# Mixture-of-experts kernel: router and expert layers in one block, and a last segment that prepares no next one

## The chip, the cores and the metric

One Trainium2 chip, one core. The metric is the device time of one execution in microseconds, the median of three runs.

## The reference

The kernel computes a stack of layers on x of shape (2, 256, 32, 32), that is 2 batches of 1024 tokens with 256 channels: three attention layers, then a router with 8 expert layers, another attention and a small table-like layer. The change touches the router and the experts alone:

```
keys = x @ gate_Wk.T + gate_bk
scores = jnp.einsum('bsd,ed->bse', keys, expert_queries) * D ** (-0.5)
probs = jax.nn.softmax(scores, axis=-1)
_, idx = jax.lax.top_k(probs, K)
mask = jax.nn.one_hot(idx, E, dtype=probs.dtype).sum(-2)
gated = probs * mask
gated = gated / (gated.sum(-1, keepdims=True) + 1e-09)
eo = jax.vmap(_expert, in_axes=(None,) + (0,) * 12)(x, Wqkv, bqkv, ...)
return jnp.einsum('ebsd,bse->bsd', eo, gated)
```

Each expert is a transformer layer: eight-head softmax attention over all 1024 tokens of a batch, projection, layer norm, two GELU layers, layer norm. Each token has two experts (K is 2), so an expert's queries and everything behind them are needed only for the tokens that chose it, while its keys and values are needed for all tokens.

## The kernel before, in words

**Order of the stages.** Each stage is a block: every engine runs its own program, and between blocks all engines meet at a barrier. `experts` (L1772) runs `route` (L762) and then `expert_layers` (L1032), which has two blocks: a short one in which VectorE sets constants (L1109 to L1122), and the main one.

**Router.** VectorE normalizes the tokens into `x_tm`; TensorE transposes them into `xt` (which the experts' keys and values are computed from later) and makes the scores in PSUM. VectorE ranks the experts of each token, works out the row in DRAM of each of its two copies (`slots`, L896), and last writes `counts` (L903): for each expert and batch, how many tiles of 128 rows it has, from 1 to 8. GpSimd scatters the tokens to DRAM with 32 indirect DMAs (L822 to L826), all tiles' first choice and then all tiles' second choice, and waits for all.

**Segments.** The experts' work runs in 16 segments, one for each expert and batch, in this order: expert 0 batch 0, expert 0 batch 1, expert 1 batch 0, and so on. An odd segment is one of batch 1. How many rows a segment has is known only at run time, so each engine's program has one body for each batch and count m (`leaf`, L999), eight for each batch. The class `Segments` (L944) writes them: at a body's start the engine reads the count of the following segment from SBUF into a register (`load`, L961), at its end it branches to the body that fits (`choose`, L972). Four of the engines place a prefetch hint for the body of m = 2 at the start of the present one (L1001); TensorE places hints for the right body ahead of its feed-forward (`hint`, L964). The branch that also asks whether another expert follows is L978; where none does it jumps to the end.

A body handles its rows in chunks of 256 (c chunks, the last of them w tiles wide). It first does the attention of the segment, then prepares the following one, then does its own feed-forward part. To prepare (TensorE L1705, VectorE L1369, ScalarE L1466) is: four key products (L1712), of which ScalarE keeps a high part (L1470) and VectorE the low part (L1361); SyncE stacks the parts in SBUF with 24 DMAs (`stack_k`, L1160); value products (L1734); the transposition (L1499) of the first 256 rows, loaded from the scattered rows in DRAM (L1150), their copy to SBUF (L1299), the queries (L1507), their high part (L1424) and low part (L1304) and their 12 stacking DMAs (`stack_q`, L1152, L1157); then the first score products (L1554), laid between the products of the second feed-forward layer, with VectorE's maxima (L1332). Between these, TensorE also does the last sums (L1592), the projection (L1609) and the transposition (L1515) of the segment that is ending. GpSimd adds the output bias (L1222), makes the sums over pairs (L1260) and both layer norms (L1227 to L1236) and writes the results to DRAM (L1252); VectorE adds the second feed-forward bias (L1309) and then the residual (L1316); the last segment's residual comes behind the branch to the end (`last_stats`, L1324).

**The first segment.** `prepare_first` does the same preparation alone. SyncE loads the key and value weights when the main block begins (L1213), waits for a first key product, and then loads the query weights and the token tile, stacks keys and queries, and loads the output weights.

**The last segment.** The body of segment 15 prepares a segment 16. It computes keys, values and queries from expert 0's weights and the rows in DRAM, and first scores; nothing reads them.

**Waits.** `hold` is a wait with a semaphore increment behind it; it costs what a wait costs. SyncE's DMAs are issued in program order, so one that waits holds up all behind it.

## Time and profile before

| what | value |
|---|---|
| median of 3 runs | 2512.38 us (2511.95 to 2521.03) |
| the profiled execution's own time | 2513.0 us |
| its span, first to last instruction | 2511.4 us |
| TensorE busy (matmuls) | 2057.6 us, 82% |
| VectorE busy | 1155.8 us, 46% |
| ScalarE busy | 764.1 us, 30% |
| GpSimd busy | 601.5 us, 24% |
| mean granted TensorE clock | 0.865 of 2.4 GHz |

How to read it: the profile is of one execution. Times in the timeline are microseconds from the first instruction. PE is TensorE's matmul, PEld its weight load, DVE VectorE, ACT ScalarE, POOL GpSimd; a q behind an engine means its instruction queue, and SPq is SyncE's, which issues most DMAs. An entry names engine, line, operation, what is written <- what is read, the shapes, and how many instructions are merged in it (xN); in brackets stands how long the engine was idle before it and what ended that. "issue" there means that the engine waited for nothing that the profile shows: branches, register work and the fetching of code fall under it. The granted clock is a share of 2.4 GHz; 0.50 is 1.2 GHz. One fp32 matmul appears as more than one record, so counts of records are not counts of instructions in the source.

### The profile page before, as it was taken

The numbers are of one execution on the slowest core, as the hardware profiler recorded it, in microseconds if no ns is written. First come the engines' busy times: TensorE is split into PE (matmuls) and PEld (weight loads), VectorE is DVE, ScalarE is ACT, GpSimd is POOL, SyncE is SP. The second block draws the span as 40 slices with busy tenths as digits, with TensorE's granted clock in tenths as the row PEclk, the third lists the DMA queues.
The fourth block names the chain that finished last, engine by engine and source line by source line (L and its number), as shares of the span: only waits on it lengthen the run. The fifth ranks groups of instructions, "written<-read, shape, count | busy, mean of one in ns | idle before, by whom it ended". The sixth has DMA issues, their size and how long they took to land. (4 is left out here: it accounts for less than half of the span.)

```text
span 2511.4 us, 35474 instructions
## 1 busy us (share of the span) xinstructions
PE 2057.6 (82%) x12042; PEld 1335.1 (53%) x12043; DVE 1155.8 (46%) x2085; ACT 764.1 (30%) x1438; POOL 601.5 (24%) x607
## 2 busy tenths in 40 slices
PE   7997574269979989989998997889899988781968
PEld 4543243136555755655666665556556656551753
DVE  4434675244366354444635434354544343434453
ACT  1211210033334344333434332243443343220302
POOL 0000211311333153313323231132433132215000
PEclk9997796579899999898989977899997987785989
DMA  7000000333330302232321223323112313333000
GB/s 318 1 0 6 23 0 20 95 90 79 73 82 14 83 28 56 74 81 58 90 59 46 57 76 79 87 63 79 28 43 65 103 48 85 79 88 93 1 10 34
DMA packets 98205, 156.87 MB, mean 62 GB/s; under 512 B 20481, under 2 KB 50209, under 8 KB 95841
## 3 DMA queue, kind: packets, MB, share of 16 engines
q1 hardware_dynamic: 92976, 138.84, 21.1%
q0 software_dynamic: 4912, 14.42, 1.7%
q8 instruction: 124, 2.03, 0.4%
q14 instruction: 193, 1.57, 0.2%
HBM read 51.75 MB, written 29.10 MB: 32 GB/s over the span
## 5 line engine op out<-in xcount | busy, mean ns | idle before, releaser
L1332 DVE TENSOR_REDUCE moe_mx<-moe_banks 128x1 f32<-128x1024 f32 x348 | 415.6, 1219 | 311.9 <-PE moe_banks L1554 283.6
L1464 ACT ACTIVATE moe_prob<-moe_banks 128x512 f32<-128x512 f32 (+1 forms) x736 | 374.3, 531 | 365.7 <-PE moe_banks L1577 350.6
L1577 PE MATMUL moe_banks<-moe_qs,moe_ks 98*128 98x256 f32 (+1 forms) x1472 | 342.5, 339 | 57.5 <-ACT moe_prob L1464 38.9
L1577 PEld LDWEIGHTS moe_banks<-moe_qs,moe_ks 98*128 98x128 f32 x1472 | 266.6, 222 | 195.7 <-ACT moe_prob L1464 101.8
L1554 PE MATMUL moe_banks<-moe_ks,moe_qs 96*128 96x512 f32 x696 | 293.2, 508 | 66.0 <-DMA moe_qs<-moe_qlo 39.4
L1260 POOL TENSOR_TENSOR moe_acc<-moe_prob 128x512 f32<-128x512 f32 (+1 forms) x184 | 202.6, 1123 | 544.9 <-ACT moe_prob L1464 540.7
L1587 PE MATMUL moe_banks<-moe_prob,moe_val 128*32 128x256 f32 (+1 forms) x2944 | 239.8, 403 | 1.1
L1554 PEld LDWEIGHTS moe_banks<-moe_ks,moe_qs 96*128 96x128 f32 x696 | 128.9, 215 | 160.1 <-DVE moe_mx L1332 60.8
L1712 PE MATMUL moe_banks<-experts_xt,moe_wkv 128*128 128x512 f32 x272 | 136.4, 638 | 63.9 <-DMA moe_bv<-in_moe_bv 63.9
L1361 DVE SCALAR_TENSOR_TENSOR moe_klo<-moe_banks,moe_bk,moe_khi 128x512 fp32r<-128x512 f32 x68 | 51.0, 751 | 265.5 <-ACT moe_khi L1470 265.1
L1523 PE MATMUL moe_banks<-moe_w,moe_ht 128*128 128x256 f32 x624 | 163.5, 390 | 0.0
L1538 PE MATMUL moe_banks<-moe_x1t,moe_w 128*128 128x256 f32 (+1 forms) x736 | 146.0, 352 | 14.4 <-ACT moe_x1t L1428 14.1
L1342 DVE RECIPROCAL moe_rden<-moe_banks 128x256 f32<-128x256 f32 (+1 forms) x46 | 69.5, 1510 | 160.4 <-PE moe_banks L1592 160.4
L1538 PEld LDWEIGHTS moe_banks<-moe_x1t,moe_w 128*128 128x128 f32 x736 | 118.7, 189 | 42.2 <-issue 20.1
L1523 PEld LDWEIGHTS moe_banks<-moe_w,moe_ht 128*128 128x128 f32 x624 | 121.8, 197 | 21.7
L1444 ACT ACTIVATE moe_ht<-moe_banks,moe_bf 128x256 f32<-128x256 f32 (+1 forms) x184 | 81.1, 441 | 147.7 <-PE moe_banks L1538 145.4
L1734 PE MATMUL moe_banks<-moe_wkv,experts_xt 128*128 128x256 f32 x544 | 125.8, 379 | 0.0
L1227 POOL TENSOR_SCALAR moe_small<-moe_mv 128x2 f32<-128x2 f32 (+1 forms) x46 | 10.6, 229 | 464.8 <-DVE moe_mv L1355 332.0
L1470 ACT ACTIVATE moe_khi<-moe_banks,moe_bk 128x512 fp32r<-128x512 f32 x68 | 46.7, 687 | 235.8 <-PE moe_banks L1712 235.8
L1712 PEld LDWEIGHTS moe_banks<-experts_xt,moe_wkv 128*128 128x128 f32 x272 | 52.2, 202 | 121.9 <-issue 121.0
L1734 PEld LDWEIGHTS moe_banks<-moe_wkv,experts_xt 128*128 128x128 f32 x544 | 100.8, 190 | 19.6 <-issue 8.1
L1232 POOL TENSOR_SCALAR moe_x<-moe_y,moe_mv,moe_small 128x256 f32<-128x256 f32 x85 | 103.4, 1221 | 10.0 <-POOL moe_small L1229 10.0
(370 smaller groups left out, 2611.3 us busy)
## 6 DMA issues: line engine op xcount, KB each, us to landing
moe_ks<-moe_khi SPq DMA_DIRECT2D x272, 128.0 KB, 2.4
moe_ks<-moe_klo SPq DMA_DIRECT2D x136, 128.0 KB, 2.4
slots<-early_zeros SPq DMA_DIRECT2D x16, 1024.0 KB, 25.0
moe_w<-in_moe_w SPq DMA_DIRECT2D x16, 1024.0 KB, 6.5
moe_qs<-moe_qhi SPq DMA_DIRECT2D x192, 64.0 KB, 2.0
moe_xq<-slots SPq DMA_DIRECT2D x24, 256.0 KB, 2.9
moe_qs<-moe_qlo SPq DMA_DIRECT2D x96, 64.0 KB, 2.0
slots<-moe_x POOLq DMA_DIRECT2D x23, 256.0 KB, 3.0
```

The lines of the kernel that those rows point to most:

```text
L1232: pool.tensor_scalar(out[:, t], y[:, t], mv[:, t, 0:1], rs[:, t:t + 1], ALU.subtract, ALU.mult).then_inc(step, QT // w)
L1260: pool.tensor_tensor(acc[:, x, :, 0:w * P], prob[:, 0, x, :, 0:w * P], prob[:, 1, x, :, 0:w * P], ALU.add).then_inc(acc_ready, 1)
L1332: v.tensor_reduce(mx[:, h % 2, t:t + 1], ps[:, 2 * t:2 * t + 2, :].rearrange("p a n -> p (a n)"), AX, ALU.max)\
L1444: a.activation(ht[:, k, 0:cols], ps[:, 4 + k % 2, 0:cols], ACT.Gelu, bias=bf1[:, k:k + 1]).then_inc(h_ready, 1)
L1464: a.activation(prob[:, i % 2, x, :, 0:w * P], ps[:, 4 + x % 2, :].rearrange("p (c n) -> p c n", n=QB)[:, :, 0:w * P], ACT.Exp, scale=SCALE ...
L1523: mm = pe.matmul(ps[:, 7, t * C:(t + 1) * C], ht[:, k, t * P:(t + 1) * P], w2[:, k], start=(k == 0), stop=(k == FC - 1))
L1538: mm = pe.matmul(ps[:, 4 + f % 2, 0:mine * P], w1[:, k, f * P:(f + 1) * P], x1t[:, j % 2, k, 0:mine * P], start=(k == 0), stop=(k == CC - 1))
L1554: mm = pe.matmul(ps[:, 2 * t + a, :], qs[0:KR, j % 2, h, t * P:(t + 1) * P], ks[0:KR, h, a * BANK:(a + 1) * BANK], start=True, stop=True)
L1577: mm = pe.matmul(ps[:, 4 + x % 2, c * QB:c * QB + w * P], ks[:, HG * g + x, (2 * i + c) * P:(2 * i + c + 1) * P], qs[:, j % 2, HG * g + x, ...
L1587: pe.matmul(ps[DH * x:DH * (x + 1), 6 + g, 0:w * P], val[:, k, h * DH:(h + 1) * DH], prob[:, i % 2, x, c, 0:w * P], start=(k == 0), stop=F ...
L1712: mm = pe.matmul(ps[:, i, :], wkv[:, k, o * P:(o + 1) * P], xt[:, k, b * N + h * BANK:b * N + (h + 1) * BANK], start=(k == 0), stop=(k == ...
L1734: mm = pe.matmul(ps[:, 4 + i, (t % 2) * C:(t % 2 + 1) * C], xt[:, k, b * N + t * P:b * N + (t + 1) * P], wkv[:, k, C:2 * C], start=(k == 0 ...
```

## The change

- The router's block and the experts' block become one. `route` no longer opens a block; it returns each engine's program, and `expert_layers` calls it at the head of the same engine's program. The barriers between them are gone, and semaphores stand in: `counts_ready` (counts written), `scattered[0]` and `scattered[1]` (rows of batch 0 and of batch 1 are in DRAM).
- GpSimd scatters batch 0's rows first, both choices of each tile, then batch 1's.
- The block that set constants is gone. VectorE sets them behind the router; the eight copies of ones into the keys' stack (`ones_rows`) come between the first and the second value part of the first preparation.
- SyncE issues all weights of the first segment at once behind the router's two loads, then stacks keys, and then waits for `scattered[0]` before it loads the token tile and stacks queries.
- In the first preparation TensorE makes all key and value products before it waits for the token tile. Its fourth key product waits until VectorE has read the router's counts from the same PSUM bank.
- A body is cut in two: `attend`, and then `proceed` (prepare the next, feed-forward, norms). For batch 1 a branch stands between them: to `more`, right behind it, where the count of the next segment is now read, or, in the last expert, to `end`, in which only the own segment's last sums, projection, feed-forward and norms are done.
- Buffers in SBUF are laid out in another order, so that what is written early lies outside of the router's buffers.

```diff
 def route(nc, d, mem):
-            for i in range(2):
-                for t in range(NT):
+            for t in (b * TPB + t for b in range(B) for t in range(TPB)):
+                for i in range(2):
                     pool.indirect_dma_start(mem["slots_dram"][:, :], ...,
-                                            x_tm[:, t], None).then_inc(scattered, 16)
-            pool.wait_ge(scattered, 16 * 2 * NT)
+                                            x_tm[:, t], None).then_inc(scattered[t // TPB], 16)
+            for b in range(B):
+                pool.wait_ge(scattered[b], 16 * 2 * TPB)
...
+        programs = {"sync": sync, "gpsimd": gpsimd, "vector": vector, "scalar": scalar, "tensor": tensor}
+        return programs, {"scattered": scattered, "counts_ready": counts_ready, "counts_read": lambda pe: pe.wait_ge(dve, read["counts"])}

 class Segments: run
                 with self.body(f"leaf{b}_{m}"):
-                    e = eng.snap(self.expert, min_val=0, max_val=E - 1)
-                    s, last = eng.snap(self.done), eng.snap(self.last_i)
-                    self.load(bass.ds(e * B + (b + 1), 1))
-                    leaf(e, b, c, w, s, last)
-                    eng.reg_add(self.last_i, self.done, c - 1)
-                    eng.reg_add(self.done, self.done, c)
-                    if b == B - 1:
-                        eng.reg_add(self.expert, self.expert, 1)
-                    self.choose(f"after{b}_{m}", 1 - b, self.near, f"{name}_rest{1 - b}", (self.expert, E) if b == B - 1 else None)
+                    e, s = state()
+                    if b == 0:
+                        self.load(bass.ds(e * B + 1, 1))
+                    attend(e, b, c, w, s, eng.snap(self.last_i))
+                    if b == B - 1:
+                        eng.br_lt(self.expert, E - 1, on_true=f"{name}_more{m}", on_false=f"{name}_end{m}")
+                    else:
+                        self.finish(e, b, c, w, s, m, proceed)
+                if b == B - 1:
+                    with self.body(f"more{m}"):
+                        e, s = state()
+                        self.load(bass.ds(e * B + B, 1))
+                        self.finish(e, b, c, w, s, m, proceed)
...
+        for m, c, w in sizes:
+            with self.body(f"end{m}"):
+                s = eng.snap(self.done)
+                end(E - 1, B - 1, c, w, s)
+                self.count(c)
+                eng.br(f"{name}_over")

 def expert_layers: SyncE
             def prepare_first():
-                hold(sp, k_done, 1, held_sp)
                 q_weights(0)
+                out_weights(0)
+                stack_k(0)
+                hold(sp, scattered[0], 16 * 2 * TPB, held_sp)
                 load_x(0, 0, 0)
-                stack_k(0)
                 stack_q(0, 0)
-                out_weights(0)
+                hold(sp, counts_ready, 1, held_sp)
 VectorE
+            routing["vector"](v)
+            v.wait_ge(counts_ready, 1)
+            v.memset(power[:, 0:QT], -0.5).then_inc(const_ready, 1)
...
                 keep_values(seg, 0)
+                if c == 0:
+                    ones_rows()
+                    for i in range(1, 4):
+                        keep_values(seg, i)
+                    keep_x(0, s)
+                    q_low(0, s)
+                    for h in range(HG):
+                        maximum(0, s, h)
+                    return
...
+            def end(e, b, c, w, s):
+                mix(c - 1, s, 1, w)
+                first_norm(c - 1, s, w)
+                add_bf2(0, s, width_of(0, c, w))
+                later_stats(c, w, s)
 ScalarE
+            routing["scalar"](a)
+            a.wait_ge(counts_ready, 1)
 TensorE
                 for i in range(KU):
+                    if c == 0 and i == KU - 1:
+                        routed["counts_read"](pe)
...
+                if c == 0:
+                    pe.wait_ge(klo_ready, KU)
+                    turn_x(0, s)
+                    pe.wait_ge(wq_in, 32)
+                    queries(0, s)
...
+            def end(e, b, c, w, s):
+                for step in last_sums(c - 1, s, 1, w):
+                    step()
+                project(c - 1, s, w)
+                turn_x1(0, s, c, width_of(0, c, w))
+                feed_forward(e, c, w, s, lambda: pe.wait_ge(o_read, s + c + 1), lambda: [])
```

## Rows read from the trace of the kernel before

**Rows 1.** Windows: length, busy of PE, PEld, DVE, ACT, POOL, then clock, DMA share, GB/s

```profile
430.00:445.00 15.00, 0.00 (x0) 0.00 (x0) 0.00 (x0) 0.00 (x0) 11.41 (x12) 0.50 0.30 105
...
493.00:509.00 16.00, 11.95 (x51) 8.94 (x49) 6.47 (x10) 2.51 (x6) 0.00 (x0) 0.96 0.82 192
...
900.00:905.00 5.00, 3.92 (x10) 3.21 (x11) 0.69 (x1) 2.61 (x5) 0.08 (x1) 0.50 0.17 59
```

**Rows 2.** Timeline from the scatters to the experts' first score product: start, us, engine, line

```profile
428.71 1.22 POOL L824 DMA_INDIRECT slots<-route_x_tm,all_slots  x1 [44.18 <-DVE all_slots L896]
...
429.41 0.17 DVE L903 CAST experts_counts<-route_counts_f 128x16 int32<-128x16 f32 x1
...
447.96 0.96 POOL L824 DMA_INDIRECT slots<-route_x_tm,all_slots  x1 [0.30 <-issue]
...
475.92 4.93 DVE L1118 CAST moe_ks<-all_ones 2x1024 fp32r<-2x1024 f32 x8
...
486.80 9.08 PE L1712 MATMUL moe_banks<-experts_xt,moe_wkv 128*128 128x512 f32 x16 [63.92 <-DMA moe_bv<-in_moe_bv]
...
493.26 5.24 SPq L1168 DMA_DIRECT2D moe_ks<-moe_khi  x8
...
497.44 0.60 PE L1499 MATMUL moe_banks<-all_ident,moe_xq 128*128 128x128 f32 x4
...
498.25 0.68 DVE L1299 COPY moe_xqt<-moe_banks 128x512 f32<-128x512 f32 x1
...
503.26 0.84 ACT L1424 ACTIVATE moe_qhi<-moe_banks,moe_bq 128x256 fp32r<-128x256 f32 x2 [6.66 <-PE moe_banks L1507]
...
504.14 0.88 DVE L1304 SCALAR_TENSOR_TENSOR moe_qlo<-moe_banks,moe_bq,moe_qhi 128x256 fp32r<-128x256 f32 x2 [1.91 <-ACT moe_qhi L1424]
...
509.54 1.20 SPq L1157 DMA_DIRECT2D moe_qs<-moe_qhi  x2
...
514.84 2.05 PE L1554 MATMUL moe_banks<-moe_ks,moe_qs 96*128 96x512 f32 x4 [9.89 <-DMA moe_qs<-moe_qlo]
```

**Rows 3.** DMA issues of 425:475 and 482:530: count, KB, us to landing

```profile
slots<-route_x_tm,all_slots POOLq DMA_INDIRECT x32, 2.4
...
moe_xq<-slots SPq DMA_DIRECT2D x1, 256.0 KB, 3.2
```

**Rows 4.** Timeline: query products of segment 3, after a pause of TensorE

```profile
901.08 3.78 PE L1507 MATMUL moe_banks<-moe_xqt,moe_wq 128*128 128x256 f32 x8 [6.47 <-DVE moe_xqt L1299]
```

**Rows 5.** Lines L978 and L962 on TensorE's sequencer: duration in ns, min/median/max

```profile
L978 PEldq COMPARE_BRANCH  x8: 80/91/3865, 697.8 to 2254.0; - x8
...
L962 PEldq TENSOR_LOAD <-experts_counts x17: 303/308/500, 524.0 to 2175.0; - x17
```

**Rows 6.** Timeline of the last segment, from the end of its attention

```profile
2215.40 3.22 PE L1712 MATMUL moe_banks<-experts_xt,moe_wkv 128*128 128x512 f32 x4
...
2218.55 0.64 PE L1592 MATMUL moe_banks<-moe_prob,all_ones 128*32 128x128 f32 x16
...
2229.25 0.73 POOL L1236 TENSOR_TENSOR moe_x<-moe_x,moe_be 128x256 f32<-128x256 f32 x1 [0.18 <-POOL moe_x L1234]
...
2232.59 0.38 PE L1515 MATMUL moe_banks<-all_ident,moe_x 128*128 128x128 f32 x2
...
2235.77 4.64 PE L1538 MATMUL moe_banks<-moe_x1t,moe_w 128*128 128x128 f32 x32 [1.07 <-ACT moe_x1t L1428]
...
2254.19 0.42 DVE L1309 TENSOR_TENSOR moe_zb<-moe_banks,moe_bf 128x256 f32<-128x256 f32 x1
...
2261.04 0.69 DVE L1316 TENSOR_TENSOR moe_y<-moe_zb,moe_x 128x512 f32<-128x512 f32 x1 [3.77 <-issue]
```

**Rows 7.** Line L1839, the gathers of the next stage, and a window of it

```profile
L1839 POOL DMA_INDIRECT l3a_rows<-slots,all_slots x32: 942/946/1124, 2275.3 to 2314.6; - x32
...
2305.00:2315.00 10.00, 3.39 (x12) 2.03 (x12) 8.72 (x28) 0.69 (x2) 7.56 (x9) 0.50 0.34 99
```

**Rows 8.** TensorE's waits, 480:2275: total us, times, longest

```profile
PE moe_banks L1569 <- issue: 24.4, 10, 10.2
```

More of the change, by code:

```diff
@@ L987, in choose, with run @@
             self.eng.br(otherwise)
-    def run(self, prepare_first, leaf):
+    def run(self, prepare_first, attend, proceed, end):
         eng, name = self.eng, self.name
@@ L1181, in leaf @@
                     hold(sp, y_ready, s + 1, held_sp)
+                    for half in scattered:
+                        hold(sp, half, 16 * 2 * TPB, held_sp)
                     ff_weights(e)
@@ L1214, in _ @@
             segments = Segments(sp, "sp", counts)
-            s, last = segments.run(prepare_first, leaf)
+            s, last = segments.run(prepare_first, attend, proceed, lambda e, b, c, w, s: None)
+            hold(sp, wkv_in, 48 * (E + 1), held_sp)
             hold(sp, ys_out, 16 * s, held_sp)
@@ L1291, in _ @@
             pool.reg_mov(last_row, 0)
-            s, last = Segments(pool, "pool", counts).run(prepare_first, leaf)
+            s, last = Segments(pool, "pool", counts).run(prepare_first, attend, proceed, end)
             last_second_norm(s, last)
@@ L1414, in leaf, with proceed @@
                     add_bf2(j + 1, s, width_of(j + 1, c, w))
[L1416 removed]
+            def proceed(e, b, c, w, s):
+                prepare(e * B + b + 1, s + c, c, w, s)
+                later_stats(c, w, s)
[3 more added lines that the diff above has]
+                add_bf2(0, s, width_of(0, c, w))
+                later_stats(c, w, s)
+            s, last = Segments(v, "dve", counts).run(lambda: prepare(0, 0, 0, QT, 0), attend, proceed, end)
             last_stats(s, last)
```

131 lines of the change are left out of this document (71 added, 60 removed).

## The prediction

> **What bounds the kernel now.** TensorE is busy 82% of the span by the table above, but what this change touches are two stretches where it is idle. I read the windows first, then the timeline of each stretch, then the queue's own instructions.
>
> Between router and experts TensorE, VectorE and ScalarE do nothing from 430 to 445 us, and its clock is granted at 0.50, the 1.2 GHz level [rows 1]. The reader is to see one chain [rows 2]: GpSimd starts 32 scatters at 428.71, though the counts are written by 429.41 + 0.17 = 429.58; a barrier; VectorE sets constants in a block of its own (the eight copies into the keys' stack are 4.93 us of it); a barrier; only then is the first weight loaded, and the first key product starts at 486.80 after 63.92 us idle. The key stack begins at 493.26, the query stack at 509.54, and the first score product runs at 514.84. At the other end the last segment computes keys, values, queries and scores that nobody reads.
>
> **Start of the experts.** The weights for keys, queries and output are now issued behind the router's two loads, long before use and into queues that are then empty, so they cost nothing. Key products depend on the router's transposed tokens and weights alone, so they run while VectorE finishes the router; only ScalarE's high parts wait for the counts at 429.58. VectorE first sets its constants. I allow 3 us, so the key stack starts at 432.5 at the latest; it takes 509.54 - 493.26 = 16.3 us of SyncE's queue [rows 2] and ends by 449. What remains on the path is the scatter of the first half, whose 16 scatters now come first. The sixteenth starts at 447.96 and takes 0.96, so 448.92. Landing adds 2.4 (scatter), then issue 0.4 and landing 3.2 for the token tile [rows 3]: 454.9.
> From there, in order [rows 2]:
> - transposes, 0.60 in a busy stretch, taken double as TensorE has been idle: 1.2;
> - copy to SBUF 0.68;
> - query products 3.78, the price at clock 0.50 [rows 1, 4];
> - high parts 0.84, low parts 0.88;
> - some 0.2 from engine to engine, five times: 1.0.
>
> That is 8.4, so 463.3. From the first query DMA to the first score product is 514.84 - 509.54 = 5.3: 468.6. Before it was 514.84, so 46.2 us are gained. One subtraction: the scatters hold the DMA engines 0.30 and the key stack 0.82 [rows 1]; together 1.12, an excess of at most 0.12 x 16.3 = 2 us. I take 1. Start: **45**. Bounds: 49 (queries at the fast level, no excess) and 38 (the constants' copies delaying scatters by 4.93, and the excess in full, counted once more for the query stack).
>
> What is cheap only because something hides it: VectorE's eight copies now lie between key and value work and would end at about 441, 14 us before the token tile. GpSimd is held by its scatters until about 472 (sixteen more at 1.28 from 448.92, and the landing) and adds the first bias then; its first work for the attention comes after the score products of four heads, which begin at 468.6, the jump and the first exponentials. SyncE's feed-forward weights wait for all scatters; it gets there at about 471, so it loses 1 us or so, and the weights are first used a whole attention later. The thinnest of these covers is GpSimd's.
>
> **Between segments.** After every odd segment's attention each engine now compares and branches to a block that lies right behind it, and reads the next count there and not at the segment's start. The same comparison with an adjacent target is in the trace: on TensorE's queue a median of 91 ns, and 3865 ns for the one that jumps far [rows 5]. Reading a count is 0.31 [rows 5] plus about as much register work, by my estimate. This is moved, and in the new place nothing hides it on TensorE: seven segments times 0.1 to 0.9. Bounds 0 and 6.5; I take **-2**, since the old place was idle for part of it too. The other engines have long waits before their next work here. The added waits on SyncE (both scatters at each even segment, one ahead of the odd segment's tile) are for values long reached.
>
> **The end.** All times from [rows 6]. Attention ends at 2215.4. TensorE now jumps far, 3.87 [rows 5], so the last sums start at 2219.3 instead of 2218.55, and at the slow level they take about 1.1 for 0.64. That is 1.2 late, but reciprocal and product on VectorE then have no key part ahead of them, and the projection no key units. I take the two as equal, so that the normed rows are there when they were, at 2229.25 + 0.73 = 2230. The transposition, which stood at 2232.59 behind values and queries, then runs at once (0.38, twice that at the slow level), and its copy on ScalarE has neither query parts nor a table load in its way: feed-forward starts at 2231.6 for 2235.77, 4.2 earlier. From there to VectorE's reading of the result took 2254.19 - 2235.77 = 18.4, with waits for query DMAs and 16 score products in between. Alone it is 4.64 for the first layer and as much for the second (half as many products of twice the columns), 9.3, plus 1.8 for the first products at the slow level: 11.1. So VectorE reads at 2242.7, 11.5 earlier. After that came two maxima and 3.77 of jump, 6.85 in all; I keep 4.2 of it (jump and GELU side by side), 2.6 won. End: **14**. Bounds 6 (all of the feed-forward at the slow level, 18.6) and 18 (no jump).
>
> **Sum.** 45 - 2 + 14 = 57. The profiled execution took 2513.0 us (span 2511.4), so 2456.0; against the median of 2512.38 that is 2455.4.
>
> **A page against a row.** GpSimd's indirect DMAs run beside a busy VectorE elsewhere: in the gathers of the next stage VectorE is busy 8.72 of 10 us, and each gather takes 942 to 1124 ns, median 946 [rows 7]. So I charge no delay. The Trainium skill, "SBUF — State Buffer", in its warning that DVE blocks DMA, says that while VectorE runs a copy in a two-port mode GpSimd can't write descriptors. By that rule the eight copies (4.93 us, float to float32r in SBUF) would push the sixteenth scatter back by their length, and the sum would be 52. These copies are not among those seen beside the gathers, so it is the first rival.
>
> **Rivals.**
> 1. *The scatters are slowed by VectorE's new work beside them.* For: up to 429 us VectorE's work and the scatters never overlapped before, and the copies are another form than what runs beside the gathers. Against: [rows 7]. Price 4.93 for the copies alone [rows 2], 9 with memsets and the key parts: 2460 to 2464. Chance 0.14.
> 2. *The first tile still waits for all 32 scatters* (the split in halves doesn't take effect). (447.96 - 428.71) / 15 = 1.28 each, sixteen more: +20.5, so 2476. Nothing in the diff speaks for it, as each half has its own semaphore. Chance 0.05.
> 3. *The branch inside odd segments leaves what TensorE's sequencer has at hand.* Seven times 3.87 [rows 5] is 27: 2481. Against: the same comparison cost 0.09 in the median, the target being next to it. The Trainium skill, "Runtime: NRT & Kernel Launch", § Instruction fetch mechanics, says that only a taken branch out of the two-page window stalls; by that rule, the trace agrees. Chance 0.08.
> 4. *Slower: the new branch also spoils the prefetch that was hinted for the next segment.* Place: the start of every segment behind an odd one. The longest such gap on TensorE is 10.2 us [rows 8]; seven are 71, more than the 59 gained: 2525. It decides from 59 / 7 = 8.4 us each. Against: TensorE marks its hint behind the new branch. Chance 0.03.
>
> No effect at all: 0.02.
>
> **How the numbers follow.** Forecast 0.68, 2455. Best case 49 + 18 - 0 = 67: 2445. Worst case 38 + 6 - 6.5 = 37.5: 2475. Rival 1 lies within; rivals 3 and 4 and no effect, 0.13 in all, lie outside, and rival 2 at the edge. Some 0.5% (12.5 us) is what a measurement of this kernel can tell from no change: faster 0.95 (forecast and rivals 1 to 3), same 0.02, slower 0.03.
>
> **What would show it.** Right: key products begin before 430 us, a first token load near 452, the first score product at 467 to 471, and all the next segments shifted by one amount that shrinks by no more than 6 us to the last one; no product of keys after 2160 us; some 32 us from the last attention product to the second norm's sum, where it was 2261.0 - 2215.4 = 45.6. Wrong: scatters further apart than 1.3 us while VectorE copies (rival 1); the token load after 470 (2); a gap of 4 us on TensorE ahead of the key products of odd segments (3); gaps of 8 and more at segment starts (4). If the first score product comes at 468 and the time is still above 2475, the loss is between segments.

## The result and the profile after

| | before | changed |
|---|---|---|
| median, us (lowest to highest) | 2512.16 (2503.24 to 2521.03), 4 runs | 2441.23 (2437.06 to 2448.96), 4 runs |
| profiled execution: time, span, clock | 2513.0, 2511.4, 0.865 | 2448.96, 2447.3, 0.865 |

The ratio is 0.9721 with the 95% interval 0.9679 to 0.9764: 71 us less, with an interval from 59 to 81, where 57 were forecast and the range ended at 67. Between the two profiled executions it is 64.1. Two more measurements of the changed kernel, in rounds with the kernel before on the same chip, gave 0.9689 (0.9641 to 0.9736) and 0.9708 (0.9661 to 0.9755).

**The start.** Timeline of the changed kernel, the rows that answer to [rows 2]; the scatter of 448.35 is the sixteenth.

```profile
428.56 1.22 POOL L822 DMA_INDIRECT slots<-route_x_tm,all_slots  x1 [43.57 <-DVE all_slots L895]
...
435.64 5.26 DVE L1332 CAST moe_ks<-all_ones 2x1024 fp32r<-2x1024 f32 x8
...
448.35 0.96 POOL L822 DMA_INDIRECT slots<-route_x_tm,all_slots  x1 [0.30 <-issue]
...
452.39 0.40 SPq L1157 DMA_DIRECT2D moe_xq<-slots  x1
...
455.57 1.09 PE L1564 MATMUL moe_banks<-all_ident,moe_xq 128*128 128x128 f32 x4 [17.50 <-DMA moe_xq<-slots]
456.69 0.69 DVE L1337 COPY moe_xqt<-moe_banks 128x512 f32<-128x512 f32 x1 [13.88 <-PE moe_banks L1564]
457.53 3.75 PE L1572 MATMUL moe_banks<-moe_xqt,moe_wq 128*128 128x256 f32 x8 [0.88 <-DVE moe_xqt L1337]
461.32 0.84 ACT L1485 ACTIVATE moe_qhi<-moe_banks,moe_bq 128x256 fp32r<-128x256 f32 x2 [29.43 <-PE moe_banks L1572]
462.19 0.88 DVE L1342 SCALAR_TENSOR_TENSOR moe_qlo<-moe_banks,moe_bq,moe_qhi 128x256 fp32r<-128x256 f32 x2 [4.81 <-ACT moe_qhi L1485]
463.18 1.21 SPq L1164 DMA_DIRECT2D moe_qs<-moe_qhi  x2
...
469.12 1.19 PE L1619 MATMUL moe_banks<-moe_ks,moe_qs 96*128 96x512 f32 x2 [7.83 <-DMA moe_qs<-moe_qlo]
...
489.04 1.09 PE L1634 MATMUL moe_banks<-all_ident,moe_mpad 128*98 128x128 f32 x4 [9.40 <-issue]
```

The chain is the forecast one: sixteenth scatter, token tile, transposes, copy, queries at the slow level, high and low parts, query stack, score product at 469.12 instead of 514.84. The last row is new for the reader: the first transposition of maxima, the start of the first segment's attention, follows a jump that left TensorE idle for 9.40 us. In the kernel before it stood at 532.68, behind 7.66.

**The end.** Timeline of the changed kernel, which answers to [rows 6]:

```profile
2170.74 1.08 PE L1657 MATMUL moe_banks<-moe_prob,all_ones 128*32 128x128 f32 x16 [3.74 <-issue]
2171.87 0.96 DVE L1380 RECIPROCAL moe_rden<-moe_banks 128x128 f32<-128x128 f32 x1 [15.22 <-PE moe_banks L1657]
2173.21 2.07 PE L1674 MATMUL moe_banks<-moe_wo,moe_ctxt 128*128 128x256 f32 x4 [1.39 <-DVE moe_ctxt L1382]
...
2180.34 0.72 POOL L1252 TENSOR_TENSOR moe_x<-moe_x,moe_be 128x256 f32<-128x256 f32 x1 [0.18 <-POOL moe_x L1250]
2181.11 0.69 PE L1580 MATMUL moe_banks<-all_ident,moe_x 128*128 128x128 f32 x2 [5.83 <-POOL moe_x L1252]
2182.58 6.20 PE L1603 MATMUL moe_banks<-moe_x1t,moe_w 128*128 128x128 f32 x32 [0.78 <-ACT moe_x1t L1489]
2188.62 3.62 PE L1588 MATMUL moe_banks<-moe_w,moe_ht 128*128 128x256 f32 x16
2192.28 0.42 DVE L1347 TENSOR_TENSOR moe_zb<-moe_banks,moe_bf 128x256 f32<-128x256 f32 x1 [15.67 <-PE moe_banks L1588]
2195.67 0.69 DVE L1354 TENSOR_TENSOR moe_y<-moe_zb,moe_x 128x512 f32<-128x512 f32 x1 [2.97 <-issue]
...
2205.21 0.81 POOL L1268 DMA_DIRECT2D slots<-moe_x  x1 [0.78 <-POOL moe_x L1252]
...
2211.62 1.08 POOL L1920 DMA_INDIRECT l3a_rows<-slots,all_slots  x1 [5.60 <-POOLq L1063]
```

No key product, query or score is left in it, and TensorE's two feed-forward layers follow each other without a pause. The second norm's sum (L1354) comes 28.7 us behind the last attention product, 45.6 before.

**Where the time went.** I cut both traces at five instructions: the product that counts the router's choices, the first transposition of maxima of the first and of the last segment, the last attention product with values, and the first gather of the next stage. In brackets stand the microseconds of that stretch at 1.2 GHz, which are its length times 2 times (1 less its mean granted clock), summed from the clock's own records.

```
                     to count    to first att.  to last att.    to values    to gather    to the end
before              422.0 (105)  110.6 ( 94)   1643.3 (340)   39.5 (28)   59.8 (22)   236.1 (86)
changed             421.9 (105)   67.1 ( 50)   1638.6 (360)   39.4 (27)   44.6 (31)   235.7 (89)
changed, 2nd trace  423.2 (114)   67.2 ( 47)   1622.0 (301)   39.1 (29)   44.0 (34)   234.7 (91)
changed, 3rd trace  425.4 (124)   67.9 ( 47)   1633.7 (334)   39.3 (28)   43.6 (37)   236.0 (86)
```

The start gives 43.5, the end 15.2. The middle, which holds the starts of 15 of the 16 segments, needs care, since the clock differs from one execution to the next. The first segment of the middle in two traces of the same changed kernel, as windows (length, busy time of PE, PEld, DVE, ACT and POOL, granted clock, DMA share, GB/s), shows it; first the first trace:

```profile
489.04:576.30 87.26, 81.91 (x473) 53.76 (x474) 33.65 (x49) 30.27 (x54) 17.19 (x15) 0.83 0.24 57
```

and then the second:

```profile
490.44:569.58 79.14, 73.43 (x473) 48.82 (x474) 34.38 (x49) 30.14 (x54) 17.15 (x15) 0.96 0.27 63
```

The work is the same, but the first has 28.9 us at 1.2 GHz and the second 7.0: 8.1 us more for 21.9 us of slow clock, 0.37 each. A fit over the 15 segments of the 14 traces of this study gives the same 0.37. With it the middle can be put at equal clock (its length less 0.37 times its slow microseconds): **1516.3 before; 1504.3, 1509.9 and 1509.1 in the three traces of the changed kernel**. The middle is 6 to 12 us shorter, 8.5 in the mean, where I had forecast 2 longer. The slope is not exact: fitted to the whole middles of the nine traces listed below that read the count late, it is 0.30, and the three kernels that read it early are then 9, 6 and 5 us above the line.

### The profile page after: what moved, and what is told of

Its sections match the earlier page's. It is cut to its first block and busy times, and to the rows that moved or that the text cites. A ratio compares the mean times of both kernels' runs of the same rounds, so it can differ in the third digit from the quotient of the medians.

```text
span 2447.3 us, 35269 instructions
## 1 busy us (share of the span) xinstructions
PE 2048.1 (84%) x11966; PEld 1330.2 (54%) x11967; DVE 1142.0 (47%) x2058; ACT 760.6 (31%) x1432; POOL 601.2 (25%) x606
## 5 line engine op out<-in xcount | busy, mean ns | idle before, releaser
L1370 DVE TENSOR_REDUCE moe_mx<-moe_banks 128x1 f32<-128x1024 f32 x340 | 406.3, 1219 | 290.6 <-PE moe_banks L1619 279.9
L1642 PE MATMUL moe_banks<-moe_qs,moe_ks 98*128 98x256 f32 (+1 forms) x1472 | 348.0, 343 | 52.2 <-ACT moe_prob L1525 39.6
L1380 DVE RECIPROCAL moe_rden<-moe_banks 128x256 f32<-128x256 f32 (+1 forms) x46 | 69.5, 1510 | 177.3 <-PE moe_banks L1657 177.3
L1779 PE MATMUL moe_banks<-experts_xt,moe_wkv 128*128 128x512 f32 x256 | 124.8, 623 | 0.0
L1801 PE MATMUL moe_banks<-moe_wkv,experts_xt 128*128 128x256 f32 x512 | 118.1, 379 | 0.0
L1657 PE MATMUL moe_banks<-moe_prob,all_ones 128*32 128x256 f32 (+1 forms) x1472 | 102.9, 371 | 3.7 <-issue 3.7
L1801 PEld LDWEIGHTS moe_banks<-moe_wkv,experts_xt 128*128 128x128 f32 x512 | 94.9, 190 | 18.5 <-issue 7.7
L1652 PEld LDWEIGHTS moe_banks<-moe_prob,moe_val 128*32 128x32 f32 x2944 | 67.9, 118 | 57.2 <-ACT moe_prob L1525 11.8
```

The costliest lines, as they stand in the source:

```text
L1370: v.tensor_reduce(mx[:, h % 2, t:t + 1], ps[:, 2 * t:2 * t + 2, :].rearrange("p a n -> p (a n)"), AX, ALU.max)\
L1642: mm = pe.matmul(ps[:, 4 + x % 2, c * QB:c * QB + w * P], ks[:, HG * g + x, (2 * i + c) * P:(2 * i + c + 1) * P], qs[:, j % 2, HG * g + x, ...
L1652: pe.matmul(ps[DH * x:DH * (x + 1), 6 + g, 0:w * P], val[:, k, h * DH:(h + 1) * DH], prob[:, i % 2, x, c, 0:w * P], start=(k == 0), stop=F ...
L1657: mm = pe.matmul(ps[DH * x:DH * (x + 1), 6 + g, QB:QB + w * P], ones[:, 0:DH], prob[:, i % 2, x, c, 0:w * P], start=False, stop=(i == CP - ...
L1779: mm = pe.matmul(ps[:, i, :], wkv[:, k, o * P:(o + 1) * P], xt[:, k, b * N + h * BANK:b * N + (h + 1) * BANK], start=(k == 0), stop=(k == ...
L1801: mm = pe.matmul(ps[:, 4 + i, (t % 2) * C:(t % 2 + 1) * C], xt[:, k, b * N + t * P:b * N + (t + 1) * P], wkv[:, k, C:2 * C], start=(k == 0 ...
```

## The experiments

The kernels ran in three groups, each on one chip with 11 runs of the kernel before beside them: medians of 2518.3, 2518.4 and 2521.0 us, single runs from 2496 to 2544. Most of that spread goes with the clock: in these 33 runs the time rises by 0.35 us with each microsecond at 1.2 GHz, and of a standard deviation of 10.8 us that leaves 2.6. The ratios below are those measured, with their 95% intervals; where two savings are given, the smaller follows from the ratio and the larger from the medians. "middle" is the stretch from the first to the last attention at equal clock.

**after_again** and **after_third** are the changed kernel once more.

> The changed kernel once more, for a ratio from more rounds. If the 71 us between the medians (forecast 57) are real, the median lies 67 to 75 us under that of the kernel before on this chip. If part of them was the luck of how TensorE's clock was granted in a few runs, it lies 57 to 64 us under it.

> The changed kernel a third time, beside the others on the same chip: 1508 to 1514 us from first to last attention at equal clock.

The ratios are 0.9689 and 0.9708, the medians 2434.5 of 6 runs and 2447.1 of 4. Both intervals (to 0.9736 and to 0.9755) end below the forecast's 57 us (a ratio of 0.977), so the extra is no luck of four runs. The first saving is larger than the 67 to 75 us expected, 78 by the ratio and 84 between the medians; the second is 74. The third trace's middle, 1509.1, is within what was expected.

**join_only**: the joined block without the cut body. The bodies `more` and `end` go too, and `choose` asks for another expert as in the kernel before.

```diff
-                    if b == 0:
-                        self.load(bass.ds(e * B + 1, 1))
+                    self.load(bass.ds(e * B + (b + 1), 1))
                     attend(e, b, c, w, s, eng.snap(self.last_i))
-                    if b == B - 1:
-                        eng.br_lt(self.expert, E - 1, on_true=f"{name}_more{m}", on_false=f"{name}_end{m}")
-                    else:
-                        self.finish(e, b, c, w, s, m, proceed)
...
+                    self.finish(e, b, c, w, s, m, proceed)
```

> The router and the experts in one block as in the changed kernel, but no branch inside the odd segments, the next count read at their start as before, and the last segment prepares a following one as before. Theory (the start gives 45, the rest of the 71 comes from the segments' new shape and from the end): first score product near 469, last attention's end 44 to 46 us earlier than in the kernel before, the same shift at every segment start within 2 us, time 45 us under before. Rival 1 (joining itself gives the extra, for instance because the bodies lie elsewhere in the code): 50 us or more under before, and the shift grows from segment to segment. Rival 2 (the clock's phases): the shift wanders up and down by 5 us or more along the segments with the granted clock.

The ratio is 0.9835 (0.9778 to 0.9893), the median 2469.4: 41 to 49 us less. The first score product stands at 468.3, the stretch from the count to the first attention takes 67.7 us, the middle 1514.4. So joining gives 42.9 at the start, and 2 in the middle, which one trace doesn't tell from nothing, and the stretch from the last values to the gather is 61.1, 1.3 longer than before. The shift did not stay within 2 us along the segments: it grew by 8.0, of which 6 are the 16 us less at the slow level in this trace.

**end_only**: blocks, barriers and constants as before, the cut body and the short end as in the changed kernel. The diff is the reverse of the change's for the router's programs, the constants, SyncE's `prepare_first` and the first preparation.

> Router and experts in blocks of their own with barriers and the constants' block between them as before; the branch in the odd segments, the moved load and the short last segment of the changed kernel. Theory: the end gives 17 (last attention to second norm's sum in 28.7 us for 45.6) and the segments' new shape 5 to 9, together 22 to 26 under before. My forecast as it stood: 14 less 2, so 12 under before. Rival (the end gives more than the 17 in later stages): time more than 17 us under before though the next stage's gathers start only 17 earlier.

The ratio is 0.9890 (0.9837 to 0.9942), the median 2487.7: 28 to 31 us less, with an interval from 15 to 41. The start is as before (109.8), the middle is **1505.5**, and the last values to the gather take 39.8. So the short end is worth 20.0 here (17 expected) and the cut body 10.8 in the middle (5 to 9 expected): the middle's gain goes with the cut body, not with the joining.

**all_scatters**: the first token tile waits for both halves.

```diff
-                hold(sp, scattered[0], 16 * 2 * TPB, held_sp)
+                for half in scattered:
+                    hold(sp, half, 16 * 2 * TPB, held_sp)
                 load_x(0, 0, 0)
```

> The changed kernel, but the first token tile waits for all 32 scatters instead of the first 16. If the first half's scatters are what the first score product waits for, the sixteen others add 16 x 1.28 = 20.5 us: token load at 473, first score product at 489 to 490, time 20 us above the changed kernel. If key stacking or VectorE's work is the bound, less: 10 us or under.

The ratio is 0.9750 (0.9693 to 0.9807), the median 2453.5. The count to the first attention took 84.5 for 67.1: 17.4 more. From the trace of all_scatters:

```profile
470.84 0.96 POOL L822 DMA_INDIRECT slots<-route_x_tm,all_slots  x1 [0.30 <-issue]
473.33 0.40 SPq L1157 DMA_DIRECT2D moe_xq<-slots  x1
```

The sixteen scatters took their 20.2 us (450.64 to 470.84), but the load now followed the last one's start by 2.49 us, and the sixteenth's by 4.04 in the changed kernel. What differs is how long a scatter takes to land, and it goes with the stacking of the keys, which SyncE issues from 434.3 to 453 in the third trace of the changed kernel. The scatters issued in two of its windows, first 436 to 452 us and then 459 to 468.5, with their median us to landing in the last field:

```profile
slots<-route_x_tm,all_slots POOLq DMA_INDIRECT x13, 4.1
...
slots<-route_x_tm,all_slots POOLq DMA_INDIRECT x9, 2.4
```

The DMA engines are busy 0.90 of the first window and 0.33 of the second. Scatters go on in both, so they are not what makes the landing longer; in end_only, where the keys are stacked later, all 32 land in 2.4 to 2.7 us. The scatters of the first half are the bound of the start, as forecast.

**copies_x3**: VectorE's copies beside the scatters three times.

```diff
                     ones_rows()
+                    v.wait_ge(const_ready, 4 + H)
+                    ones_rows()
+                    v.wait_ge(const_ready, 4 + 2 * H)
+                    ones_rows()
...
-                pe.wait_ge(const_ready, 4 + H)
+                pe.wait_ge(const_ready, 4 + 3 * H)
```

> The changed kernel with VectorE's eight copies of ones into the keys' stack made three times, so that they fill the stretch in which GpSimd issues the first half's scatters (the results are the same). By the rule that such copies stop GpSimd's indirect DMAs, 16 more copies of 0.6 us push the sixteenth scatter back by up to 9.8 us, and the first score product with it. By the rows of the changed kernel (steps of 1.32 us while the copies run, 1.27 otherwise) it is 0.5 to 1 us.

The ratio is 0.9671 (0.9623 to 0.9719). Timeline of copies_x3:

```profile
429.96 1.22 POOL L822 DMA_INDIRECT slots<-route_x_tm,all_slots  x1 [44.18 <-DVE all_slots L895]
...
437.05 15.84 DVE L1332 CAST moe_ks<-all_ones 2x1024 fp32r<-2x1024 f32 x24
438.16 1.01 POOL L822 DMA_INDIRECT slots<-route_x_tm,all_slots  x1 [0.30 <-issue]
439.48 1.01 POOL L822 DMA_INDIRECT slots<-route_x_tm,all_slots  x1 [0.30 <-issue]
...
450.06 1.01 POOL L822 DMA_INDIRECT slots<-route_x_tm,all_slots  x1 [0.30 <-issue]
...
454.28 0.40 SPq L1157 DMA_DIRECT2D moe_xq<-slots  x1
```

VectorE is busy with copies for 15.84 us on end, and the scatters beside them come every 1.32 us instead of 1.26. The sixteenth starts 20.10 behind the first, 19.79 in the changed kernel: 0.3 us for 16 more copies, under the 0.5 to 1 expected. In both traces one step more, the sixth, at which the copies begin, takes 1.6 us; in hint_first, with the same copies, no step does, so it is not shown to be theirs. The first attention starts after the same 67.2.

**load_first** and **loads_late**: where the next count is read. load_first puts the read of odd segments back to their start, with the branch and the short end kept; loads_late moves it behind the attention in even segments too.

```diff
 load_first
-                    if b == 0:
-                        self.load(bass.ds(e * B + 1, 1))
+                    self.load(bass.ds(e * B + (b + 1), 1))
                     attend(e, b, c, w, s, eng.snap(self.last_i))
...
-                        self.load(bass.ds(e * B + B, 1))
 loads_late
-                    if b == 0:
-                        self.load(bass.ds(e * B + 1, 1))
                     attend(e, b, c, w, s, eng.snap(self.last_i))
+                    if b == 0:
+                        self.load(bass.ds(e * B + 1, 1))
```

> The changed kernel, but in odd segments the next count is again read at the start of the segment (the branch and the short end stay). Theory A (the new place of the read is what shortens the segments: at the start it stands ahead of the first maximum on VectorE and of the first move on ScalarE, and these are on the path there): VectorE's idle gap ahead of its first work in odd segments grows back by about 1 us, from some 3.0 to 4.0 and from 6.5 to 7.4, ScalarE's in segments 3 and 11 from 6 to 9, and the stretch from the first to the last attention gets 7 to 10 us longer at equal clock. Theory B (the bodies' new places in the code are what counts, or the branch): under 2 us, the gaps stay as they are in the changed kernel.

> The changed kernel, and the read of the next count moved behind the attention in even segments too. Theory A: as in the odd segments, 1 us less idle at each of the 7 even starts after the first, so 5 to 8 us less from first to last attention at equal clock, a version faster than both kernels. Theory B: under 2 us either way.

load_first: the ratio is 0.9697 (0.9656 to 0.9738), the median 2448.6, the middle **1513.0**, 5.2 more than the mean of the changed kernel's three traces, where 7 to 10 was expected. The rows below are of the start of segment 9, an odd one: TensorE's first product, the first maximum that VectorE takes, TensorE's score product that waits for it, and, for the kernel before, VectorE's read of the count. Kernel before:

```profile
L962 DVEq TENSOR_LOAD <-experts_counts x1: 322/322/322, 1556.3 to 1556.3; - x1
```

```profile
1551.53 0.64 PE L1569 MATMUL moe_banks<-all_ident,moe_mpad 128*98 128x128 f32 x4 [1.07 <-issue]
...
1557.12 1.23 DVE L1332 TENSOR_REDUCE moe_mx<-moe_banks 128x1 f32<-128x1024 f32 x1 [4.05 <-issue]
...
1558.40 1.22 PE L1554 MATMUL moe_banks<-moe_ks,moe_qs 96*128 96x512 f32 x2 [2.69 <-DVE moe_mx L1332]
```

Changed kernel:

```profile
1509.81 0.64 PE L1634 MATMUL moe_banks<-all_ident,moe_mpad 128*98 128x128 f32 x4 [0.25 <-issue]
...
1515.46 1.22 DVE L1370 TENSOR_REDUCE moe_mx<-moe_banks 128x1 f32<-128x1024 f32 x1 [3.29 <-issue]
...
1516.73 1.22 PE L1619 MATMUL moe_banks<-moe_ks,moe_qs 96*128 96x512 f32 x2 [2.61 <-DVE moe_mx L1370]
```

load_first:

```profile
1504.84 0.64 PE L1632 MATMUL moe_banks<-all_ident,moe_mpad 128*98 128x128 f32 x4 [1.08 <-issue]
...
1510.53 1.23 DVE L1368 TENSOR_REDUCE moe_mx<-moe_banks 128x1 f32<-128x1024 f32 x1 [4.16 <-issue]
...
1511.81 1.22 PE L1617 MATMUL moe_banks<-moe_ks,moe_qs 96*128 96x512 f32 x2 [2.83 <-DVE moe_mx L1368]
```

The reader is to see that the read begins at 1556.3 and VectorE's work at 1557.12: 0.8 us between them, with nothing to hide it: TensorE's next score product waits 2.69 us for that maximum. Without it VectorE's gap is 3.29, with it again 4.16. TensorE's own read is on the path too: its gap ahead of the first product is 1.07, 0.25 without the read and 1.08 with it. At the starts of segments 1, 5, 13 and 15 it was 0.37, 0.48, 0.42 and 1.14 before, is 0.41, 0.34, 0.36 and 1.17 in load_first, and 0.00, 0.00, 0.00 and 0.25 in the changed kernel; over all odd segments that makes 3 us on TensorE alone. In the other odd segments in which VectorE's gap shows in all three, it goes the same way (before, changed, load_first): segment 3 7.58, 6.34 and 7.58; segment 7 4.04, 2.98 and 3.66; segment 11 7.27, 6.50 and 7.04; segment 15 4.07, 3.28 and 3.85. ScalarE in segment 3 has 9.15, 6.07 and 6.51, so it did not go back to the 9 that I expected: most of its change there is not the read's place.

loads_late: the ratio is 0.9675 (0.9636 to 0.9714), the median 2437.7, the middle 1503.9, the lowest of all. Against the three traces of the changed kernel (mean 1507.8) that is 4, of an expected 5 to 8; but one of those three is at 1504.3, and loads_late's trace has the most slow clock of all (387 us), so that with 0.30 for 0.37 the 4 us are gone. A gain from the even segments is not shown.

**pad**: 120 instructions per engine, never run, ahead of the bodies.

```diff
-        self.choose("first", 0, self.near, f"{name}_rest0")
+        self.choose("first", 0, self.near, f"{name}_pad")
+        with self.body("pad"):
+            for _ in range(60):
+                eng.reg_add(self.done, self.done, self.last_i)
+                eng.reg_add(self.last_i, self.last_i, self.done)
+            eng.br(f"{name}_rest0")
```

> The changed kernel with 120 register additions per engine, never executed, in a block ahead of the first segment's body, so that every body lies 120 instructions further on. If the places of the bodies make the extra gain between segments, the idle gaps at segment starts change by 2 us or more in several segments and the stretch from first to last attention changes by 4 us or more at equal clock. If it is where the count is read, single gaps may change but the stretch stays within 3 us of the changed kernel's.

The ratio is 0.9697 (0.9652 to 0.9742), the median 2443.0, the middle 1507.3: inside the changed kernel's three. Yet VectorE's gaps moved: those at the starts of segments 5, 8, 13 and 14 are 2.95, 3.96, 2.95 and 3.99, and none of the four is over 1.5 in any trace of the changed kernel. The kernel before had all four (3.92, 3.84, 4.09 and 4.27), so their absence looked like a part of the gain; pad has them and keeps the gain. In copies_x3, where only VectorE has more instructions ahead of its bodies, they are there too (3.25, 3.82, 2.98 and 4.00). So the bodies' places shift single gaps, and the middle stays. At the end the places do count. In pad the second norm's sum follows ScalarE at once:

```profile
2186.23 0.69 DVE L1359 TENSOR_TENSOR moe_y<-moe_zb,moe_x 128x512 f32<-128x512 f32 x1 [0.66 <-ACT moe_zb L1498]
```

where the changed kernel has 2.97 of issue, and from the last values to the gather it takes 41.0 for 44.6.

**hint_first**: TensorE reads the first count and marks the hint for the first body in its idle time.

```diff
...
                 if c == 0:
+                    pe.wait_ge(counts_ready, 1)
+                    segments.load(slice(0, 1))
+                    segments.hint()
                     pe.wait_ge(klo_ready, KU)
                     turn_x(0, s)
...
-                pe.wait_ge(counts_ready, 1)
```

The parts left out zero three registers ahead of the first preparation and take TensorE's read of the first count away from behind the score products. So the read (0.31 us by [rows 5]) leaves the gap together with the jump.

> The changed kernel, but TensorE waits for the counts, reads the first one and marks the hint for the first segment's body ahead of the token tile's transposes, in time in which it is idle. The 9.4 to 9.7 us gap ahead of the first transposition of the maxima goes to under 3 us. If nothing else is late there, the first attention and the end come 7 us earlier; if VectorE's and ScalarE's own jumps (3 to 4 us) come last next, 3 to 5 us.

The ratio is 0.9622 (0.9587 to 0.9656), the median 2426.7. The count to the first attention is 58.1 instead of 67.1: 9.0 us, where 7 were expected at most. From its trace:

```profile
484.00 0.45 PE L1637 MATMUL moe_banks<-all_ident,moe_mpad 128*98 128x128 f32 x1 [0.68 <-issue]
```

**hint_end**: hint_first, loads_late, and a hint for the short end ahead of the last half of an odd segment's attention.

```diff
-                        eng.br_lt(self.expert, E - 1, on_true=f"{name}_more{m}", on_false=f"{name}_end{m}")
+                        branch = eng.br_eq(self.expert, E - 1, on_true=f"{name}_end{m}", on_false=f"{name}_more{m}")
+                        if "end" in self.hints:
+                            branch.branch_hint(self.hints.pop("end"))
...
+                        if b == B - 1:
+                            with pe.If(e == E - 1):
+                                segments.hints["end"] = pe.mark_branch_hint_location()
+                                pe.nop()
                         attend(j, s, 1, w,
```

> As hint_first with the loads behind the attention, and TensorE also marks a hint for the short end's body before the last half of each odd segment's attention (the comparison tests for the last expert). The gap of 2.3 to 3.7 us ahead of the last sums at the end goes to under 1.5; VectorE has its own jump there, so at most 1 to 2 us come of it. The start gives 9 as in hint_first.

The ratio is 0.9610 (0.9572 to 0.9647), the median **2418.6** (2408.8 to 2429.7): 98 to 102 us under the kernel before and 29 under the changed kernel in the same group. The start takes 57.2, the middle 1504.3, the last values to the gather 39.5. The gap ahead of the last sums, 3.74 in the changed kernel, is gone; the second row is the same group in hint_end:

```profile
2141.01 0.41 PEld L1660 LDWEIGHTS moe_banks<-moe_prob,all_ones 128*32 128x32 f32 x16 [0.47 <-issue]
2141.04 0.65 PE L1660 MATMUL moe_banks<-moe_prob,all_ones 128*32 128x128 f32 x16
```

The end gave more than the 1 to 2 us that I expected: the projection's four products took 1.13 us at a granted clock of 1.00, for 2.07 at 0.50 in the changed kernel. Beside the changed kernel's third trace the start is 10.7 us shorter, the end 4.1 and the middle 4.8 at equal clock; the middle also had 22 us less at the slow level (312 for 334), which is 8. These make 28 of the 29.

**all_hints**: hint_first and loads_late, and VectorE and ScalarE mark a hint for the size that comes.

```diff
-                    if self.near is NEAR:
+                    if self.near is NEAR and name not in ("dve", "act"):
                         self.hints[self.near[0]] = eng.mark_branch_hint_location()
...
                 prepare(e * B + b + 1, s + c, c, w, s)
+                segments.hint()
                 later_stats(c, w, s)
...
                 prepare(e * B + b + 1, s + c)
+                segments.hint()
                 feed_forward(c, w, s)
```

> Hint for the first segment on TensorE as in hint_first, the read of the next count behind the attention in all segments, and VectorE and ScalarE mark their hint behind that read for the size that comes (three sizes), not at the body's start for one size only. If their jumps at segment starts (VectorE up to 11.5 us, ScalarE up to 9.2) are on the path, the stretch from first to last attention gets 15 to 40 us shorter at equal clock than in the changed kernel; if one of the two engines' hints is used up too early, or TensorE is late anyway, under 5. With the 9 us of the start: 2395 to 2430.

A miss. The ratio is 0.9717 (0.9679 to 0.9755), the median 2442.8, the middle 1517.6, some 10 us longer than in the changed kernel, so that the start's 10 us are eaten. ScalarE's gaps over 1.5 us in segments 1, 5, 8, 13 and 14 went, but those in the larger segments (8.53 in segment 2, 6.23 in 3, 6.83 in 10) stayed, and VectorE kept gaps of 3.1 to 9.7 in twelve segments. The loss lies between the start of a segment's attention and the next key products, with 4.2 and 2.4 us of it in segments 0 and 1, and there VectorE has gaps of 6.43 and 3.73 us that the changed kernel doesn't have. The edit also takes away these two engines' hint for m = 2 at a body's start; whether that or the new hints' place makes the loss was not tried.

## Why the prediction was right and wrong

**Start, 45 forecast: right.** 45.7 us at the first score product (468.6 forecast, 469.12 measured), 43.5 at the first attention, as TensorE's jump took 9.40 for 7.66. That the number is so close is in part luck. The sixteenth scatter started at 448.35 (447.96 taken) and took 4.04 to the load's start, as the keys were being stacked beside it; I had taken 2.4, but counted it from the scatter's end, which adds 0.96 that the row doesn't have. So the token load stood at 452.39 (451.3) and the first transposition of the tile at 455.57 (454.9); the queries took 3.75 (3.78), and the query stack's first DMA to the score product 5.9 (5.3). The 1 us that I took off for the busy DMA engines covers these. all_scatters shows that the first half's scatters are the bound.

**Between segments, -2 forecast: the step that failed.** I priced the count's new place on TensorE alone, as something that nothing hides behind the attention, gave it a loss of 2, bounds 0 to 6.5, and put the old place at next to nothing. Both were wrong, and with them the sign. In the new place TensorE shows no idle time (the key products' row below). In the old place, at the start of an odd segment, the read stood on the path: on VectorE it cost 0.8 us (the rows at 1556.3 and 1557.12) ahead of a maximum that TensorE waits for, and on TensorE 0.4 to 0.9 us ahead of the first product in five of the eight odd segments, 1.07 to 0.25 and 1.14 to 0.25 in segments 9 and 15. The middle is the same 1513 to 1516 in the three kernels that read at the start of odd segments (before, join_only, load_first) and 1504 to 1510 in the nine that read behind the attention (the changed kernel three times, end_only, all_scatters, copies_x3, pad, hint_first, loads_late). Taking the means, 1514.6 and 1506.8, the early read goes with some 8 us more, with a scatter of 2 to 3. load_first, which differs from the changed kernel in the read alone, gives 5.2 in one trace, so of the 8.5 us in the middle 5 to 8 are the read's; whether the rest is anything but scatter is not shown. Against the bodies' places as the cause speak pad and join_only, in which they also moved, and against the branch speaks load_first, which has it. all_hints is left out of this comparison, as hints of its own lie in the middle, and hint_end, at 1504.3, is a version with one more hint.

**End, 14 forecast: right mechanism, the term too small.** To the second norm's sum it gained 16.9 (45.6 to 28.7), and to the next stage's gather 15.2. TensorE's jump took 3.74 (3.87 taken). The two feed-forward layers took 9.7 of start-to-start and the second's products, 2182.58 to 2192.28, where I had 11.1 from the first product on. From there to the second norm's sum it took 3.4, with a jump of 2.97, and I had kept 4.2. From the last write to the gather it is 6.4 for 4.7 us, in join_only 6.4 and in end_only 4.7: joining the blocks gives 1.7 back there. What is late at that barrier is not settled. This end is worth 15 to 20 from one version to the other (end_only 20.0, pad 18.8). In both the jump of 2.97 ahead of the second norm's sum is gone, which is 2.3, and end_only has no 1.7 to give back; in pad the bodies' places alone make the difference.

**Sum.** 43.5 at the start, 8.5 in the middle and 15.2 at the end are 67, against 71 (59 to 81 by the interval) between medians. Of the 14 us by which the forecast of 57 was short, the middle makes some 10 and the end 1; the start gave 1.5 less than forecast. The profiled execution of the changed kernel had 20 us more of the slow clock in its middle than that of before, 7 us of time, and so showed only 64. My range was made from the bounds of three terms, and the middle's term had no gain in it at all.

**Rival 1, slowed scatters: no.** It was 0.06 us per scatter beside the copies (1.32 for 1.26, just past the 1.3 that I had named as a sign), and 0.3 in all for three times the copies. The rule of the Trainium skill, "SBUF — State Buffer", in its warning that DVE blocks DMA, would have made it 9.8: for these copies (two partitions of 1024, float to float32r) the trace disagrees with it, as 24 of them on end held back no scatter. **Rival 2, all scatters:** no, and worth 17.4, for which I had 20.5; 1.55 of the difference is the shorter landing. **Rival 3, the branch:** no. The page of the changed kernel gives the key products as a group of 256 records with, in the last field, the idle time ahead of them:

```profile
L1779 PE MATMUL moe_banks<-experts_xt,moe_wkv 128*128 128x512 f32 x256 | 124.8, 623 | 0.0
```

That is none in all, behind the branch to the adjacent block as elsewhere. The Trainium skill, "Runtime: NRT & Kernel Launch", § Instruction fetch mechanics, says that a taken branch stalls when its target lies outside the window of two pages that is held. The trace agrees with it as far as it goes: 0.0 us ahead of the block right behind the branch, 3.74 ahead of the far one. **Rival 4, spoiled hints:** TensorE's longest gap at a later segment's start is 9.84, in segment 2, where it was 10.19 before.

## What to carry to other kernels

Price a moved instruction at its old place as well as at its new one, and on every engine that issues it: what stands behind a jump is on the path of each engine that has work waiting there. Where an engine waits for data ahead of a far jump whose target is known by then, read the target and mark its hint in that wait; two such hints gave some 14 us here. Compare long kernels by stretches between the same instructions, each with its own time at the slow clock, since two traces of one kernel differ by as much as a small change.

## What the runs showed of the hardware

- One microsecond of granted clock at 1.2 GHz instead of 2.4 costs the middle 0.37 us (0.30 by whole middles). The 33 runs of the kernel before beside these experiments range from 2496 to 2544 us; the middle of 14 traces has 301 to 387 us at the slow level for nearly the same work.
- VectorE's copies of two partitions, float to float32r, go with steps of 1.32 instead of 1.26 us between GpSimd's indirect DMAs beside them, and 16 more copies make the sixteenth only 0.3 us later.
- GpSimd's indirect DMAs took 2.4 us from issue to landing by themselves, and 4.1 in the median while SyncE's DMAs stacked the keys and the DMA engines were busy 0.90 of the time.
- Moving all bodies by 120 instructions made four idle gaps of 3 to 4 us on VectorE where the changed kernel had none over 1.5, with the middle the same and the end 3 us shorter: such gaps come and go with code placement, and only those on the path count.
- A hint marked by TensorE in its idle time ahead of the token tile, with the count's read moved there too, cut a gap of 9.40 us to 0.68. Hints of VectorE and ScalarE marked ahead of their longer stretches of work left most of their jumps of 3 to 9 us in place.
